# One of the three convolution taps moved from VectorE to ScalarE and GpSimd in half of the blocks of two groups, with a new order of steps

**Profile.** One profiled execution on the slowest core, in us unless ns is written; L12 is line 12 of the kernel. 1 busy time (PEld: TensorE's weight loads), 2 busy tenths in 40 slices (PEclk: granted clock), 3 DMA queues, 4 the chain that ended last, 5 costly groups with the idle time before them and its releaser, 6 DMA issues.

```text
span 527.3 us, 10762 instructions
## 1 busy us (share of the span) xinstructions
PE 488.3 (93%) x3518; PEld 361.1 (68%) x3520; DVE 448.2 (85%) x1253; ACT 381.6 (72%) x1073; POOL 300.0 (57%) x320
## 2 busy tenths in 40 slices
...
DMA packets 10882, 11.29 MB, mean 21 GB/s; under 512 B 535, under 2 KB 9931, under 8 KB 10700
## 3 DMA queue, kind: packets, MB, share of 16 engines
...
...
## 4 chain that ended last, share of the span: by engine, by line
PE 60%; DVE 21%; ACT 8%; POOL 5%; issue 4%; DMA 1%; DVEq 0%; POOLq 0%; ACTq 0%
PE bank L1486 19%; PE bank L1478 11%; PE bank L1495 8%; PE bank L1552 5%; PE bank L1570 5%; PE bank L1603 4%; POOL rnorm L744 2%; DVE hconv L1201 2%; POOL qk L755 2%; PE bank L1547 2%; DVE hconv L1199 2%; PE bank L1440 1%; ACT prob L1292 1%; PE bank L1590 1%; PE bank L1435 1%
## 5 line engine op out<-in xcount | busy, mean ns | idle before, releaser
L744 POOL TENSOR_TENSOR rnorm<-ssqc,minus_half 128x8 f32<-128x8 f32 x64 | 108.1, 1689 | 5.3
L1486 PE MATMUL bank<-late_weights,yT 128*128 128x512 f32 x192 | 99.5, 614 | 0.2
L1292 ACT ACTIVATE prob<-bank,nmax 128x128 f32<-128x128 f32 x256 | 90.7, 383 | 7.4 <-DVE nmax L1050 7.1
L755 POOL TENSOR_TENSOR qk<-t_cos,rnorm 128x512 f32<-128x512 f32 x64 | 66.6, 1042 | 42.5 <-issue 37.7
L765 POOL TENSOR_TENSOR prob<-prob,rinv 128x512 f32<-128x512 f32 x64 | 67.1, 1052 | 21.0 <-DVE rinv L1058 21.0
L1292 ACT ACTIVATION_READ_ACCUMULATOR prob<-bank,nmax 128x1 f32 x256 | 57.0, 223 | 0.0
L1277 ACT ACTIVATE sq<-bank 128x512 f32<-128x512 f32 x64 | 38.5, 616 | 12.7 <-PE bank L1486 11.6
L1044 DVE TENSOR_TENSOR t_cos<-t_cos,t_sin 128x512 f32<-128x512 f32 x64 | 45.8, 715 | 2.2
L1603 PE MATMUL bank<-zT,w1g 128*128 128x256 f32 (+1 forms) x192 | 46.6, 381 | 0.1
L1050 DVE TENSOR_REDUCE nmax<-bank 128x4 f32<-128x512 f32 x64 | 43.1, 678 | 3.9 <-PE bank L1552 3.8
L1021 DVE TENSOR_REDUCE ssq<-sq 128x8 f32<-128x512 f32 x64 | 42.8, 674 | 2.3 <-ACT sq L1277 2.1
...
## 6 DMA issues: line engine op xcount, KB each, us to landing
...
```

What stands on the lines that cost most here:

```text
L744: rnorm_ready.raised_by(pool.tensor_tensor(rnorm[:, p, heads], ssqc[:, p, heads], minus_half[:, 0:HEADS], ALU.pow))
L755: qk_ready.raised_by(pool.tensor_tensor(qk[:, p, part, :].rearrange("p (h d) -> p h d", h=HEADS), t_cos[:, p, part, :].rearrange("p (h d) ...
L1292: ins = act.activation(prob[:, p, s, h, :], banks.of(g, ("sim", i, s))[:, h * 128:h * 128 + 128], ACT.Exp, bias=nmax[:, p, HALF * s + h:HA ...
L1486: ins = pe.matmul(bk.of(g, name)[0:rows, 0:cols], lhsT, rhs, start=(n == 0), stop=(n == len(pairs) - 1))
```

**Old kernel.**

| what | value |
|---|---|
| median of three runs | 527.35 us (525.64 to 527.47) |
| profiled execution, its own time | 529.08 us |
| its span in the profile | 527.3 us |
| TensorE matmul busy | 488.3 us (93%) |
| VectorE busy | 448.2 us (85%) |
| ScalarE busy | 381.6 us (72%) |
| GpSimd busy | 300.0 us (57%) |
| chain that ended last | TensorE 60%, VectorE 21%, ScalarE 8%, GpSimd 5%, issue 4% of the span |

**Reference program.**

```python
def bit_linear(x, w):
    xq = x + jax.lax.stop_gradient(act_quant(x) - x)
    wq = w + jax.lax.stop_gradient(weight_quant(w) - w)
    return jnp.einsum('bsd,hd->bsh', xq, wq)

def depthwise_conv1d(x_bcl, w, b):
    y = jax.lax.conv_general_dilated(x_bcl, w, window_strides=(1,), padding=[(1, 1)], dimension_numbers=('NCH', 'OIH', 'NCH'), feature_group_count=x_bcl.shape[1])
    return y + b[None, :, None]
h = bit_linear(x, w1)                      # 128 -> 512 features
h = depthwise_conv1d(h.transpose(0, 2, 1), conv_w, conv_b)
h = h.transpose(0, 2, 1)
h = jax.nn.silu(h)
return bit_linear(h, w2)                   # 512 -> 128 features
```

**Modification.** In groups 2 and 3 of the code (the third and fourth group), the blocks k = 0 and k = 2 of each chunk get their left tap in another way: eight block steps of the twenty-four. ScalarE, after the centre tap, writes the left tap's product from the bank into one of two new buffers, `left_tap`, and only then tells VectorE that the block is ready. VectorE adds the right tap alone and frees the bank. GpSimd waits for that and adds the buffer to `hconv`. TensorE waits for GpSimd's sum before it turns the blocks, and ScalarE waits for it before it reuses a buffer. All other blocks keep the two VectorE additions.

Besides, nearly the whole of ORDER after its first three lines is replaced by another arrangement of the same steps. The two ends of the string are shown here.

```diff
-    warm.0.23 norm.0.1 yT.0.0.0 warm.0.24 vprime.1 sst.1 ss.0.0.0 pq.0.0 yT.0.0.1 rot.0.0.0 pq.0.1 sxn.1 pk.0.0
-    ss.0.0.1 sct.1 rot.0.0.1 ss.0.1.0 spk.1 rot.0.1.0 pq.0.2 tq.0.0 ss.0.1.1 stx.1 pk.0.1 pq.0.3 pk.0.2 ss.0.2.0
...
+    warm.0.23 norm.0.1 yT.0.0.0 warm.0.24 sct.1 sst.1 spk.1 ss.0.0.0 sxn.1 pq.0.0 rot.0.0.0 pk.0.0 ss.0.0.1 ss.0.1.0
+    yT.0.0.1 pq.0.1 rot.0.0.1 rot.0.1.0 pk.0.1 stx.1 pv.0.0 spq.1 pk.0.2 pv.0.1 ss.0.1.1 pq.0.2 rot.0.1.1 tq.0.0
...
-    p1.3.0 h.2.3 hq.2.2 p2.3.0 vc.3.0 p1T.3.0 hqT.2.2 c2s.3.0 hq.2.3 p1.3.1 a.3.0 ffn.2.0 p2.3.1 s2c.3.0 g.3.0
-    mix.3.0 vc.3.1 p1T.3.1 mixT.3.0 hqT.2.3 c2s.3.1 a.3.1 ffn.2.1 s2c.3.1 g.3.1 quant.3.0 mix.3.1 dT.3.0 mixT.3.1
-    hc.3.0.0 hc.3.0.1 hc.3.0.2 hc.3.0.3 h.3.0 h.3.1 quant.3.1 hq.3.0 dT.3.1 hc.3.1.0 hc.3.1.1 hc.3.1.2 hc.3.1.3
-    hqT.3.0 hq.3.1 h.3.2 hqT.3.1 h.3.3 hq.3.2 hqT.3.2 hq.3.3 hqT.3.3 ffn.3.0 ffn.3.1
...
+    hc.3.0.3 h.3.0 quant.3.1 h.3.1 dT.3.1 hq.3.0 hc.3.1.0 hc.3.1.1 hc.3.1.2 hc.3.1.3 hqT.3.0 h.3.2 hq.3.1 hqT.3.1
+    h.3.3 hq.3.2 hqT.3.2 hq.3.3 ffn.3.0 hqT.3.3 ffn.3.1
 """
@@ -308,6 +308,7 @@
 
 
 BANK_AT = bank_uses()
+LEFT_TAPS = [(g, (c, k)) for g, (_, c, k) in told("hc") if len(CHUNKS[g]) > 1 and k % 2 == 0]
 ATTN_AT = {step: n for n, step in enumerate(steps_of("pq"))}
 INPUT_AT = {step: n for n, step in enumerate(steps_of("yT"))}
 FF_AT = {step: n for n, step in enumerate(steps_of("hs"))}
@@ -435,6 +436,7 @@
         qscale = sb("qscale", [128, 6])
         q1T = sb("q1T", [128, DHID])
         hconv = sb("hconv", [128, 4, NB, 128])
+        left_tap = sb("left_tap", [128, 2, 2, T - 1])
         q2T = sb("q2T", [128, 4, 128], BF16)
 
 
@@ -614,6 +616,7 @@
         mix_ready = Signal(sem("mix_ready"), told("mix"))
         yd_ready = Signal(sem("quantised_input_ready"), told("quant"))
         centre_ready = Signal(sem("centre_tap_ready"), told("hc"))
+        left_added = Signal(sem("left_tap_added"), LEFT_TAPS)
         silq_ready = Signal(sem("quantised_hidden_ready"), told("hq"))
         x3_stored = {a: Signal(sem(f"result_{a}_stored"), [(g, c) for g, (_, c) in told("ffn") if CHUNKS[g][c][0] == a], 16)
                      for a in range(0, NB, 2)}
@@ -774,6 +777,15 @@
                     xs_ready.raised_by(pool.tensor_tensor(xs[:, g % 2, a:b, :], x1[:, g % 2, a:b, :], y0[:, g % 2, a:b, :],
                                                           ALU.add))
 
+            def left_taps(g, c, k):
+
+                if (g, (c, k)) in LEFT_TAPS:
+                    a, b = CHUNKS[g][c]
+                    banks.wait_read(pool, g, ("hc", c, k))
+                    after = hconv[:, k, a:b, 1:T]
+                    left_added.raised_by(pool.tensor_tensor(
+                        after, after, left_tap[:, LEFT_TAPS.index((g, (c, k))) % 2, :, :], ALU.add))
+
             def difference(g, c):
 
                 a, b = CHUNKS[g][c]
@@ -797,7 +809,7 @@
                 "ss": inverse_norms, "rot": rotated, "nm": normalised,
                 "hs": feed_forward_deviations,
                 "down": with_first_residual,
-                "z_moments": last_deviations("z_moments"), "s2c": difference, "mixT": last_deviations("mixT")}
+                "z_moments": last_deviations("z_moments"), "hc": left_taps, "s2c": difference, "mixT": last_deviations("mixT")}
 
             for name, *args in schedule():
                 if name in work:
@@ -1196,8 +1208,9 @@
                 centre_ready.wait(dve, g, ("hc", c, k))
                 u = banks.of(g, ("hc", c, k))[:, 0:(b - a) * 128].rearrange("p (b t) -> p b t", b=b - a)
                 after, before = hconv[:, k, a:b, 1:T], hconv[:, k, a:b, 0:T - 1]
-                fsteps.link(dve, dve.scalar_tensor_tensor(after, u[:, :, 0:T - 1], taps[:, k, 0:1], after,
-                                                            ALU.mult, ALU.add))
+                if (g, (c, k)) not in LEFT_TAPS:
+                    fsteps.link(dve, dve.scalar_tensor_tensor(after, u[:, :, 0:T - 1], taps[:, k, 0:1], after,
+                                                                ALU.mult, ALU.add))
                 ins = dve.scalar_tensor_tensor(before, u[:, :, 1:T], taps[:, k, 2:3], before, ALU.mult, ALU.add)
                 banks.frees(g, ("hc", c, k), ins)
 
@@ -1354,9 +1367,14 @@
             def centre_tap(g, c, k):
                 a, b = CHUNKS[g][c]
                 banks.wait_filled(act, g, ("hc", c, k))
-                centre_ready.raised_by(act.activation(
-                    hconv[:, k, a:b, :], banks.of(g, ("hc", c, k))[:, 0:(b - a) * 128].rearrange("p (b t) -> p b t", b=b - a),
-                    ACT.Identity, bias=conv_b[:, k:k + 1], scale=taps[:, k, 1:2]))
+                u = banks.of(g, ("hc", c, k))[:, 0:(b - a) * 128].rearrange("p (b t) -> p b t", b=b - a)
+                ins = act.activation(hconv[:, k, a:b, :], u, ACT.Identity, bias=conv_b[:, k:k + 1], scale=taps[:, k, 1:2])
+                if (g, (c, k)) in LEFT_TAPS:
+                    n = LEFT_TAPS.index((g, (c, k)))
+                    if n >= 2:
+                        left_added.wait(act, *LEFT_TAPS[n - 2])
+                    ins = act.activation(left_tap[:, n % 2, :, :], u[:, :, 0:T - 1], ACT.Copy, scale=taps[:, k, 0:1])
+                centre_ready.raised_by(ins)
 
             def hidden_turned(g, b):
                 banks.wait_filled(act, g, ("hqT", b))
@@ -1688,6 +1706,9 @@
             def hidden(g, b):
 
                 c = [n for n in range(len(CHUNKS[g])) if b in batches_of(g, n)][0]
+                for k in range(4):
+                    if (g, (c, k)) in LEFT_TAPS:
+                        left_added.wait(pe, g, (c, k))
                 turn(g, banks, ("h", b), [hconv[:, k, b, :] for k in range(4)], read=[("hc", c, k) for k in range(4)])
 
             def hidden_turned(g, b):
```

More of the change, by code:

```diff
@@ L158 @@
     warm.0.16 warm.0.17 warm.0.18 warm.0.19 warm.0.20 small.0 tables.0 loads.0 agg.0 norm.0.0 warm.0.21 warm.0.22
-    warm.0.23 norm.0.1 yT.0.0.0 warm.0.24 vprime.1 sst.1 ss.0.0.0 pq.0.0 yT.0.0.1 rot.0.0.0 pq.0.1 sxn.1 pk.0.0
-    ss.0.0.1 sct.1 rot.0.0.1 ss.0.1.0 spk.1 rot.0.1.0 pq.0.2 tq.0.0 ss.0.1.1 stx.1 pk.0.1 pq.0.3 pk.0.2 ss.0.2.0
-    rot.0.1.1 tk.0.0 rot.0.2.0 ss.0.2.1 spq.1 tq.0.1 scores.0.0 tk.0.1 sm.0.0.0 sco.1 sdw.1 pv.0.0 scores.0.1 pv.0.1
-    sm.0.0.1 pk.0.3 rot.0.2.1 nm.0.0.0 hank.1 sm.0.1.0 nm.0.0.1 sm.0.1.1 ss.0.3.0 b1.0 rot.0.3.0 nm.0.1.0 tk.0.2
@@ L163 @@
[L163 to L217, removed]
@@ L218 @@
-    scores.3.5 sm.3.5.0 zT.2.0 hq.1.0 pk.3.7 wo.2.7 nm.3.5.0 tk.3.6 pT.3.4.0 pT.3.4.1 sm.3.5.1 qc.2.0 hs.2.1.1
-    ss.3.7.1 scores.3.6 hqT.1.0 sm.3.6.0 pv.3.5 xn.2.1.1 pv.3.6 hT.2.1.1 rot.3.7.0 kc.2.0 o.3.4 sm.3.6.1 rot.3.7.1
-    pv.3.7 nm.3.5.1 tq.3.7 hq.1.1 gu.2.1.1.0 gu.2.1.1.1 tk.3.7 nm.3.6.0 pT.3.5.0 pT.3.5.1 gu.2.1.1.2 hqT.1.1
-    scores.3.7 sm.3.7.0 nm.3.6.1 sm.3.7.1 o.3.5 down.2.1.1 s1.2.0 pT.3.6.0 nm.3.7.0 z_moments.2.1 pT.3.6.1 zn.2.1
-    s2.2.0 h.1.2 wo.3.4 p1.2.0 nm.3.7.1 wo.3.5 zT.2.1 p2.2.0 h.1.3 hq.1.2 vc.2.0 o.3.6 p1T.2.0 hs.3.1.0 qc.2.1
@@ L223 @@
-    kc.2.1 pT.3.7.0 pT.3.7.1 wo.3.6 s1.2.1 c2s.2.0 a.2.0 xn.3.1.0 s2.2.1 o.3.7 hqT.1.2 hq.1.3 s2c.2.0 hT.3.1.0
-    p1.2.1 wo.3.7 p2.2.1 hqT.1.3 g.2.0 ffn.1.0 vc.2.1 mix.2.0 p1T.2.1 vs.3.0 hs.3.1.1 c2s.2.1 a.2.1 vs.3.1 xn.3.1.1
-    s2c.2.1 mixT.2.0 gu.3.1.0.0 gu.3.1.0.1 quant.2.0 ks.3.0 hT.3.1.1 g.2.1 mix.2.1 gu.3.1.0.2 gu.3.1.1.0 dT.2.0
-    mixT.2.1 hc.2.0.0 gu.3.1.1.1 qs.3.0 quant.2.1 gu.3.1.1.2 down.3.1.0 hc.2.0.1 z_moments.3.0 hc.2.0.2 dT.2.1
-    ks.3.1 hc.2.1.0 hc.2.0.3 down.3.1.1 h.2.0 qs.3.1 zn.3.0 z_moments.3.1 h.2.1 hq.2.0 zn.3.1 hc.2.1.1 hc.2.1.2
@@ L228 @@
-    hc.2.1.3 zT.3.0 zT.3.1 hqT.2.0 qc.3.0 hq.2.1 qc.3.1 kc.3.0 kc.3.1 h.2.2 s1.3.0 s1.3.1 s2.3.0 s2.3.1 hqT.2.1
-    p1.3.0 h.2.3 hq.2.2 p2.3.0 vc.3.0 p1T.3.0 hqT.2.2 c2s.3.0 hq.2.3 p1.3.1 a.3.0 ffn.2.0 p2.3.1 s2c.3.0 g.3.0
-    mix.3.0 vc.3.1 p1T.3.1 mixT.3.0 hqT.2.3 c2s.3.1 a.3.1 ffn.2.1 s2c.3.1 g.3.1 quant.3.0 mix.3.1 dT.3.0 mixT.3.1
-    hc.3.0.0 hc.3.0.1 hc.3.0.2 hc.3.0.3 h.3.0 h.3.1 quant.3.1 hq.3.0 dT.3.1 hc.3.1.0 hc.3.1.1 hc.3.1.2 hc.3.1.3
-    hqT.3.0 hq.3.1 h.3.2 hqT.3.1 h.3.3 hq.3.2 hqT.3.2 hq.3.3 hqT.3.3 ffn.3.0 ffn.3.1
+    warm.0.23 norm.0.1 yT.0.0.0 warm.0.24 sct.1 sst.1 spk.1 ss.0.0.0 sxn.1 pq.0.0 rot.0.0.0 pk.0.0 ss.0.0.1 ss.0.1.0
@@ new lines @@
+    yT.0.0.1 pq.0.1 rot.0.0.1 rot.0.1.0 pk.0.1 stx.1 pv.0.0 spq.1 pk.0.2 pv.0.1 ss.0.1.1 pq.0.2 rot.0.1.1 tq.0.0
+    sco.1 ss.0.2.0 pq.0.3 tk.0.0 sdw.1 pk.0.3 hank.1 tq.0.1 sct.2 rot.0.2.0 scores.0.0 ss.0.2.1 sm.0.0.0 vprime.1
+    sm.0.0.1 b1.0 nm.0.0.0 rot.0.2.1 nm.0.0.1 tk.0.1 agg.1 pv.0.2 pT.0.0.0 tq.0.2 ss.0.3.0 pv.0.3 tk.0.2 scores.0.1
+    norm.1.0 yT.1.0.0 sm.0.1.0 ss.0.3.1 pT.0.0.1 scores.0.2 pq.1.0 rot.0.3.0 nm.0.1.0 sm.0.1.1 sm.0.2.0 rot.0.3.1
+    spk.2 nm.0.1.1 tq.0.3 o.0.0 pq.1.1 pk.1.0 tk.0.3 sst.2 pT.0.1.0 pT.0.1.1 scores.0.3 ss.1.0.0 sm.0.2.1 o.0.1
@@ new lines @@
+    sxn.2 w1g.0 nm.0.2.0 rot.1.0.0 pT.0.2.0 nm.0.2.1 sm.0.3.0 ss.1.0.1 wo.0.0 sm.0.3.1 ss.1.1.0 nm.0.3.0 wo.0.1
```

(14 more changed lines are left out.)

51 lines of the change are left out of this document (added).

**Predicted.** TensorE was taken to bound the middle and VectorE the end. About 1.5 us from the taps and 1.5 us from the order were taken off 527.35 us, giving about 524.4 us, range 519.0 to 528.6 us.

**Outcome.** New time over old: 0.9934, so faster.

| kernel | median | ratio to before, 95% interval |
|---|---|---|
| before (beside the change, 12 runs) | 527.29 us (525.44 to 528.92) | |
| changed (12 runs) | 523.60 us (521.90 to 524.70) | 0.9934 [0.9917, 0.9952] |

The changed kernel is 3.7 us faster, 0.66%.

A forecast was written before the change was run, and what follows sets the result against it.

The forecast's parts named there:

- The sum: Whole kernel: 527.35 us less 3.0 us, about 524.4 us; chance of faster by over 0.5% is 0.50.
- how the order gains: At both ends of the kernel, the replaced order closes some idle time of TensorE and tail gaps: 1.5 us.
- The taps' gain: In group 2's two chunks and partly group 3's first, where VectorE has other work queued: about 1.5 us.
- nothing in the last chunk: Last chunk's convolution: ScalarE 3.4 us, then VectorE about 0.95 us, 4.35 us against 4.38 us, so nothing won.
- The danger named: Each of four chunks longer by a product and hand-over, about 0.6 us: 529.8 us; slower by over 0.5%, chance 0.12.

**Why the prediction was right in its sum and wrong in steps of it.**

- **The sum.** 524.4 us was forecast, with 519.0 to 528.6 us around it and even odds for faster by over 0.5%. Measured were 523.60 us against 527.29 us, a ratio of 0.9934 [0.9917, 0.9952]. That it came within 1 us is in part luck: the larger part of the gain, the order's, came by a mechanism that it did not have.
- **The main cause** is the new order of steps, and with it a higher granted clock of TensorE. With the order alone and no tap moved the kernel took 524.14 us (0.9948 [0.9920, 0.9976]), and 524.25 us when it was measured again (0.9975 [0.9941, 1.0010], which by itself would not show a gain): 0.25 to 0.5%, of 0.66% in all. The taps are the smaller part. With the taps alone and the old order it took 525.93 us (0.9981 [0.9959, 1.0004]). Over all executions that the ratios use, TensorE's mean granted clock was 0.960 to 0.963 in the kernel before, 0.961 with the taps alone, 0.968 and 0.969 with the order alone and 0.969 in the changed kernel.
- **The step that failed: how the order gains.** The prediction gave it 1.5 us, for closing idle time of TensorE. Idle time hardly moved, 39.0 to 38.8 us, and with the order alone it was 40.9 and 41.4 us, more than before. TensorE's busy time fell from 488.3 to 482.8 us for the same 3518 matmuls, because its granted clock was at the lower of its two levels (1.2 and 2.4 GHz) for less time. (The traced execution of the kernel before was 1.8 us above its median, so these 5.5 us are more than the usual difference.)
- **Where the clock is low at the end.** The order moved it. Before, it was 0.51 from 485 to 495 us, on the matmuls of the last group's cross attention, for which VectorE waited. After, this stretch ran at 1.00, and the low clock was mostly between 470 and 480 us (0.66). All four traces with the old last steps and all five with the new ones are so. That the old place costs real time was shown without the new order. The kernel before, with 22 matmuls of constants put into TensorE's waits ahead of that stretch, kept the clock at 1.00 there, had 35.9 us in place of 37.7 to 38.7 us between the last gate-and-up matmul and the next convolution, and took 525.15 us (0.9965 [0.9943, 0.9986]). TensorE had been busy 2.87 of the 5 us ahead of the fall before, and 4.17 us over the same steps with the waits filled. The Trainium skill's page "TensorE: Matmul & The Clock Gate", section "HAM oscillation — how this bites in real kernels", describes this mechanism for a matmul loop that waits for DMA: the wait between two groups of matmuls lets the array fall back, and the next group starts on the slow clock. The two traces agree, with waits for VectorE and ScalarE in place of DMA.
- **The other part of the order's gain** was not in the prediction. In the changed kernel's trace the stretch from the first token transposes to the last gate-and-up matmul is 2.4 us shorter than before (429.6 for 432.1 us), and the first 70 us of it lost 1.7 us to the clock in place of 5.1 us. But the order alone had 432.4 us there in one execution and 429.7 us in another, so this gain comes in some executions and not in all.
- **The taps' gain was near in size and wrong in place.** 1.5 us was forecast, in the two chunks of group 2 and partly in the first of group 3, and nothing in the last chunk. The traces with either order show 9.50 us falling to 8.60 us from the first to the second chunk of group 3, and the last chunk falling from 4.38 us to 4.12 or 4.15 us, 1.1 to 1.2 us together. In group 2's part no gain is shown, as differences of the clock cover it. For the last chunk six operations of 0.566 us were counted on ScalarE, one behind the other, 3.4 us, and 0.95 us of VectorE behind them. A product takes 0.469 us and starts 0.46 us behind the centre tap, so the six took 3.12 us, and VectorE ended 1.03 us behind them.
- **The danger named** was 0.6 us more per chunk for the product ahead of VectorE's first tap and the hand-over to GpSimd, 529.8 us in all. A part of it is there: in the last chunk VectorE's first tap starts 1.03 us behind the first centre tap in place of 0.67 us. But VectorE does two taps fewer there, at 0.48 us each, and the chunk is shorter all the same. The hand-over cost nothing: GpSimd's last sum, 0.68 us, ended before VectorE's last tap, and the transposes started 0.26 us behind that tap in both kernels.
- **What stays open.** Where in the order the gain sits. Cut where both orders have done the same 881 steps, the new first part with the old rest took 527.52 us (1.0001 [0.9976, 1.0026]), and the old first part with the new rest 527.45 us and 527.17 us (1.0009 and 1.0018). Neither half shows a gain by its times, though both traces of the latter are shorter between the last gate-and-up matmul and the next convolution (36.3 us for 37.7 to 38.7 us). Their clock fits: the halves changed the mean granted clock by no more than 0.003, where the whole order raised it by 0.006 to 0.008. It is shown that a low clock over the cross attention costs, and that the whole order runs on a higher clock; that the clock is all of its gain, and why the halves do not raise it, is not shown. The order also sets which PSUM bank a step gets, and no run told that apart.
